# Two groups of mixing ahead, conditions read from SBUF, and the loops over the groups written out, in a mixed FFN with low-rank experts

## The chip, the cores and the metric

The kernel runs on one core of a Trainium2 chip. The metric is the device time of one execution in microseconds. Engines are named as in the profile: PE is TensorE, PEld its weight loads, DVE is VectorE, ACT is ScalarE, POOL is GpSimd, SP is SyncE; a q behind a name (POOLq, SPq, ACTq) is that engine's queue of instructions that are not compute, such as register loads and the issue of DMAs.

## The reference

With x as 64 batches of 32 channels by 512 steps, all in float32:

```python
W = weights[condition]                       # 64 of 16 matrices, 32x32
y = jnp.einsum('bct,bcd->bdt', x, W)         # the mixing; rows become 2048 x 512
base = y @ base_W.T                          # 512 x 512
logits = y @ gate_W.T                        # 28 experts
top_vals, top_idx = top_k(logits, 2); top_probs = softmax(top_vals)
h = einsum('nd,erd->ner', y, lora_A) * (gate_full * 2.0)[:, :, None]   # rank 8
out = x + base + einsum('ner,eor->no', h, lora_B)
```

`gate_full` is 28 wide, holds the two probabilities at the two best experts and is zero elsewhere.

## The kernel before, in words

The 2048 rows are 16 groups of 128 rows (four batches of 32 channels). For each group g, PE does five steps:

- `mix(g)`: the x tile (128 x 512, in `x_now`) times a block-diagonal 128 x 128 matrix in `blocks`, in four float32 matmuls that the profile counts as 8. The result, already transposed, goes to the PSUM tile `yT_ps`.
- `project(g)`: 12 matmuls of 252 columns into `hl_ps`: the 224 columns of the low-rank factors and the 28 logits.
- `base(g)`: 12 matmuls of 512 columns into `out_ps`.
- `turn(g)`: two transposes of the gated low-rank values, `gated`, into `gT_ps`.
- `lora(g)`: 6 matmuls of 512 columns that add the experts' part to `out_ps`.

Precision is kept by splitting every operand into a high part (ACT casts it, `..._hi`) and the rest (DVE or POOL subtracts, `..._lo`), and by three matmuls for each product: high by high, high by low, low by high. So `y_hi` (L259) and `y_lo` (L319) are made for each group, and once at the start the parts of `hl_w`, `base_w` and `lb`.

Between `project` and `turn` stand `top_two` (L322) and `gating` (L338): DVE finds the two best logits, ACT computes the ratio of the two probabilities (L267), and DVE builds the gate and multiplies it in (L355). `turned_hi` and `turned_lo` are the two parts of the transposed result, `finish` (L373) adds x to `out_ps` and writes `result`, which SP stores.

POOL places four 32 x 32 matrices in `blocks` for each group (`place`, L202). Which ones, it reads with a register load straight from the array `condition` in DRAM (L204). There is one `blocks`, one `x_now` and one `yT_ps`, so each of these steps waits for the one before it; ACT copies every x tile but the first from `x_all` to `x_now` (`stage`, L246).

The order of the work is written out by hand for each engine, with semaphores between the engines. Groups run in pairs in a loop on every engine (`Fori`), six turns of it, with the first pair and the last group written out. PE's order around the start is `mix(0)`, `project(0)`, three quarters of `base(0)`, `mix(1)`, the rest of `base(0)`; then for each g from 1: `turn(g-1)`, `project(g)`, `base(g)`, `mix(g+1)`, `lora(g-1)`. The last group is computed in two halves of 256 columns so that the first half can be stored while the second is computed. Before everything PE runs 8 matmuls on zeros (`WARM_UP`).

ACT's queue loads `x_now` with the first tile. SP's queue issues the mixing weights, `hl_w` in two parts, `base_w` in four with x tile 1 ahead of the last, `lb`, tiles 0, 2 and 3, and then in its loop one load and one store in turn.

## Time and profile before

| what | us |
|---|---|
| median of 3 runs (range) | 123.76 (123.46 to 124.36) |
| span of the profiled execution, first to last instruction | 120.8 |
| median less that span (the profiled execution's own time is not shown) | 2.96 |
| PE busy | 113.0, 94% of the span |
| DVE busy | 61.7, 51% |
| ACT busy | 36.5, 30% |
| POOL busy | 15.6, 13% |
| first `mix` starts | 8.04 |
| last VectorE instruction starts | 118.16 |

The shares are means over the whole span. They have to be read stretch by stretch: what an engine's idle time is worth depends on whether PE waits for it there. DMA moves 10.99 MB in all, most of it at the start, when the weights come in.

### The profile page before, as it was taken

Reading aid. Unit: us, or ns where it says so; the run is one execution under the profiler, and the core shown is the slowest. Engines: PE = TensorE matmul, PEld = TensorE weight load, DVE = VectorE, ACT = ScalarE, POOL = GpSimd, SP = SyncE. Lnnn points to the kernel's source line nnn. Section 1 sums busy time; section 2 is a strip of 40 time slices with the busy share of each in tenths; the row PEclk is TensorE's granted clock in tenths of the full one; section 3 lists DMA queues with packets and bytes.
Section 4 is the critical chain, followed back from the end, with each engine's and each line's share of the span. In section 5 each row is a group of like instructions: output and inputs, shape, how many; then the busy total and the mean of one; then the engine's idle time right before and its main releaser. Section 6 shows DMA issues by size and latency. Waiting matters only on the chain.

```text
span 120.8 us, 2403 instructions
## 1 busy us (share of the span) xinstructions
PE 113.0 (94%) x666; PEld 97.7 (81%) x666; DVE 61.7 (51%) x203; ACT 36.5 (30%) x89; POOL 15.6 (13%) x73
## 2 busy tenths in 40 slices
PE   5637999999999999999999999999999999999991
PEld 2136888898888888888988888888889888888990
DVE  1044748562745556373627455563736274555641
ACT  4226545141314141231413141412314131413110
POOL 3032420201102020202011020202020110200000
DMA  1996620031230505040221305040313210020204
GB/s 38 388 386 206 174 87 0 5 112 62 77 99 0 174 3 169 5 165 9 88 85 47 132 0 174 0 174 0 120 54 96 78 57 30 0 87 0 87 18 156
DMA packets 6404, 10.99 MB, mean 91 GB/s; under 512 B 672, under 2 KB 1440, under 8 KB 6400
## 3 DMA queue, kind: packets, MB, share of 16 engines
q1 hardware_dynamic: 6256, 10.68, 26.2%
q10 hardware_dynamic: 144, 0.26, 0.6%
q8 instruction: 2, 0.03, 0.1%
q14 instruction: 2, 0.02, 0.1%
HBM read 6.74 MB, written 4.19 MB: 91 GB/s over the span
## 4 chain that ended last, share of the span: by engine, by line
PE 91%; POOLq 4%; POOL 1%; issue 1%; ACT 0%; DVE 0%
PE out_ps L429 19%; PE out_ps L431 18%; PE out_ps L430 18%; PE yT_ps L444 13%; PE hl_ps L456 7%; PE hl_ps L463 6%; PE hl_ps L460 6%; POOLq L204 4%; PE gT_ps L491 3%; POOL blocks L214 1%; ACT y_hi L259 0%; DVE result L383 0%; POOL ident L222 0%; POOL ident L219 0%; POOLq L214 0%
## 5 line engine op out<-in xcount | busy, mean ns | idle before, releaser
L319 DVE TENSOR_TENSOR y_lo<-yT_ps,y_hi 128x512 fp32r<-128x512 f32 x16 | 11.1, 692 | 33.0 <-ACT y_hi L259 33.0
L429 PE MATMUL out_ps<-base_w_hi,y_hi 128*128 128x512 f32 (+1 forms) x68 | 26.2, 386 | 0.0
L431 PE MATMUL out_ps<-base_w_hi,y_lo 128*128 128x512 f32 (+1 forms) x68 | 25.7, 378 | 0.0
L430 PE MATMUL out_ps<-base_w_lo,y_hi 128*128 128x512 f32 (+1 forms) x68 | 25.6, 377 | 0.0
L214 POOL COPY blocks<-mix_w 32x32 f32 x64 | 13.2, 206 | 85.7 <-PE yT_ps L444 78.7
L259 ACT CAST y_hi<-yT_ps 128x512 fp32r<-128x512 f32 x16 | 9.4, 587 | 41.0 <-PE yT_ps L444 41.0
L444 PEld LDWEIGHTS yT_ps<-blocks,x_now 128*128 128x128 f32 x128 | 17.5, 199 | 5.2 <-issue 4.0
L444 PE MATMUL yT_ps<-blocks,x_now 128*128 128x128 f32 x128 | 17.8, 284 | 3.2 <-POOL blocks L214 3.2
L456 PE MATMUL hl_ps<-hl_w_hi,y_hi 128*128 128x252 f32 x64 | 17.8, 311 | 0.7 <-ACT y_hi L259 0.7
L460 PE MATMUL hl_ps<-hl_w_lo,y_hi 128*128 128x252 f32 x64 | 16.3, 287 | 0.0
L431 PEld LDWEIGHTS out_ps<-base_w_hi,y_lo 128*128 128x128 f32 x68 | 12.8, 188 | 2.7
L430 PEld LDWEIGHTS out_ps<-base_w_lo,y_hi 128*128 128x128 f32 x68 | 12.9, 190 | 1.8
L429 PEld LDWEIGHTS out_ps<-base_w_hi,y_hi 128*128 128x128 f32 x68 | 12.9, 190 | 1.7
L429 PE MATMUL out_ps<-lb_hi,gT_hi 112*128 112x512 f32 (+1 forms) x34 | 14.1, 414 | 0.0
L456 PEld LDWEIGHTS hl_ps<-hl_w_hi,y_hi 128*128 128x128 f32 x64 | 12.6, 196 | 1.0 <-ACT y_hi L259 1.0
L431 PE MATMUL out_ps<-lb_hi,gT_lo 112*128 112x512 f32 (+1 forms) x34 | 13.0, 382 | 0.0
L430 PE MATMUL out_ps<-lb_lo,gT_hi 112*128 112x512 f32 (+1 forms) x34 | 12.9, 380 | 0.0
L460 PEld LDWEIGHTS hl_ps<-hl_w_lo,y_hi 128*128 128x128 f32 x64 | 12.7, 198 | 0.0
L373 DVE TENSOR_TENSOR result<-out_ps,x_all 128x512 f32<-128x512 f32 x15 | 10.4, 691 | 3.0 <-PE out_ps L431 2.8
L278 ACT CAST gT_hi<-gT_ps 112x256 fp32r<-112x256 f32 x16 | 6.0, 373 | 16.4 <-PE gT_ps L491 16.4
L463 PE MATMUL hl_ps<-hl_w_hi,y_lo 128*128 128x252 f32 x64 | 10.5, 288 | 0.0
L267 ACT ACTIVATE ratio<-top 128x1 f32<-128x1 f32 x16 | 4.7, 294 | 16.8 <-DVE top L331 16.8
(39 smaller groups left out, 108.2 us busy)
## 6 DMA issues: line engine op xcount, KB each, us to landing
x_all<-x SPq DMA_DIRECT2D x16, 256.0 KB, 2.6
out<-result SPq DMA_DIRECT2D x15, 256.0 KB, 2.0
base_w<-base_wT SPq DMA_DIRECT2D x4, 256.0 KB, 4.8
hl_w<-hl_wT SPq DMA_DIRECT2D x2, 252.0 KB, 4.2
lb<-lora_b SPq DMA_DIRECT2D x1, 448.0 KB, 6.7
x_now<-x ACTq DMA_DIRECT2D x1, 256.0 KB, 4.0
mix_w<-mix_weights SPq DMA_DIRECT2D x1, 256.0 KB, 3.8
out<-result SPq DMA_DIRECT2D x2, 128.0 KB, 1.7
```

The lines of the kernel that those rows point to most:

```text
L214: last = nc.gpsimd.tensor_copy(blocks[own, own], mix_w[own, bass.ds(pick, 1), :].rearrange("p a d -> p (a d)"))
L259: nc.scalar.copy(y_hi[odd][:], yT_ps[:]).then_inc(y_hi_ready, 1)
L278: nc.scalar.copy(gT_hi[0:EK], gT_ps[0:EK, :, 0:P]).then_inc(gT_hi_ready, 1)
L319: nc.vector.tensor_tensor(y_lo[odd][:], yT_ps[:], y_hi[odd][:].bitcast(F32), ALU.subtract).then_inc(y_lo_ready, 1)
L373: nc.vector.tensor_tensor(result[:, odd, :], out_ps[odd][:], x_all[:, bass.ds(g, 1), :].rearrange("p a t -> p (a t)"), ALU.add).then_inc(r ...
L429: nc.tensor.matmul(dst, hi, w_hi, start=start, stop=False)
L430: nc.tensor.matmul(dst, hi, w_lo, start=False, stop=False)
L431: return nc.tensor.matmul(dst, lo, w_hi, start=False, stop=stop)
L444: last = nc.tensor.matmul(yT_ps[:, k, :], x_now[:, k * P:(k + 1) * P], blocks[:], start=True, stop=True)
L456: nc.tensor.matmul(hl_ps[:, 0:HL], y_hi[odd][:, k, :], hl_w_hi[:, k, :], start=(k == 0), stop=False)
L460: nc.tensor.matmul(hl_ps[:, 0:HL], y_hi[odd][:, k, :], hl_w_lo[:, k, :], start=False, stop=False)
L463: last = nc.tensor.matmul(hl_ps[:, 0:HL], y_lo[odd][:, k, :], hl_w_hi[:, k, :], start=False, stop=(k == TC - 1))
```

## The change

- Every loop over the groups is written out on every engine, with constants in the waits instead of registers. Each load and each store has a semaphore of its own.
- `mix` runs two groups ahead instead of one. For this there are two `yT_ps` tiles, three `y_hi` and three `y_lo` tiles (`Y_BUFS`) and four `blocks` (`BLOCK_BUFS`); `mix` reads its x tile from `x_all`, and `x_now` and `stage` are gone. A new semaphore, `based`, says when the `y` tiles of a group are free. PE's order in the steady part is `project(g)`, `base(g)`, `lora(g-1)`, `mix(g+2)`, `turn(g)`.
- The conditions of all groups come to SBUF with one DMA of 64 integers (`cond`), and the registers are loaded from there. For group 0, DVE places two of the four matrices and POOL the other two.
- ACT's queue issues that DMA and x tiles 0, 1 and 2; SP's the weights, tile 3, `lb` and then tiles 4 to 15 without a wait, before its first store.
- Within `project` and `base` the matmuls with low parts of the weights come last. POOL makes the low parts of `base_w` for k = 0 and 1, DVE for 2 and 3 (before, DVE made 0 to 2 and POOL 3). `hl_w` is split in two pieces, not four.

```diff
+        cond = sb("cond", [1, GROUPS * BATCHES], I32)
-        x_now = sb("x_now", [P, T])
-        blocks = sb("blocks", [P, P])
+        blocks = sb("blocks", [P, BLOCK_BUFS, P])
-        yT_ps = ps("yT_ps", [P, TC, P])
+        yT_ps = [ps(f"yT_ps{i}", [P, TC, P]) for i in range(2)]
...
             for k in range(TC):
-                if k == TC - 1:
-                    load(0, 1)
                 sp.dma_start(base_w[:, k, :], base_v[:, k, :]).then_inc(base_w_loaded[k], 16)
+            load_x(3)
             sp.dma_start(lb[0:EK], lora_b_v).then_inc(lb_loaded, 16)
-            load(0, 0)
-            for g in range(2, AHEAD):
-                load(g // 2, g % 2)
-            with sp.Fori(0, (GROUPS - AHEAD) // 2) as half:
-                load(half + AHEAD // 2, 0)
-                store(half, 0)
-                load(half + AHEAD // 2, 1)
-                store(half, 1)
+            for g in range(4, GROUPS):
+                load_x(g)
+            for g in range(LAST):
+                store(g)
...
-                pool.load(pick_regs, cond_g[bass.ds(g, 1), :])
+            def place(g, b0):
+                pool.load(pick_regs, cond[0:1, g * BATCHES:(g + 1) * BATCHES])
...
+                if g >= BLOCK_BUFS:
+                    pool.wait_ge(mixed, g - BLOCK_BUFS + 1)
...
+            pool.wait_ge(cond_loaded, 16)
+            place(0, 2)
+            place(1, 0)
+            place(2, 0)
+            pool.wait_ge(blocks_placed, 3)
+            for k in range(POOL_LO):
+                pool.wait_ge(base_w_hi_ready, k + 1)
+                nc.gpsimd.tensor_tensor(base_w_lo[:, k, :], base_w[:, k, :], base_w_hi[:, k, :].bitcast(F32),
+                                        ALU.subtract).then_inc(base_w_lo_pool_ready, 1)
...
-            act.dma_start(x_now[:], x_g[0]).then_inc(x_now_loaded, 16)
+            act.dma_start(cond[:], cond_row).then_inc(cond_loaded, 16)
+            for g in range(3):
+                act.dma_start(x_all[:, g, :], x_g[g]).then_inc(x_loaded[g], 16)
...
+            hl_w_split(0)
+            mixed_hi(0)
+            hl_w_split(1)
+            mixed_hi(1)
+            for k in range(TC):
+                base_w_split(k)
+            mixed_hi(2)
             gate_ratio(0)
...
+            for g in range(1, GROUPS):
+                gate_ratio(g)
+                if g + 2 < GROUPS:
+                    mixed_hi(g + 2)
+                turned_hi(g)
...
+            for b in range(2):
+                own = slice(b * C, (b + 1) * C)
+                last = nc.vector.tensor_copy(blocks[own, 0, own],
+                                             mix_w[own, bass.ds(picks[b], 1), :].rearrange("p a d -> p (a d)"))
+            last.then_inc(first_placed, 1)
+            hl_w_split(0)
+            mixed_lo(0)
+            hl_w_split(1)
+            mixed_lo(1)
             top_two(0)
+            base_w_split(2)
             gating(0)
+            base_w_split(3)
+            mixed_lo(2)
...
             mix(0)
-            project(0, 0)
-            base(0, 0, 0, TC - 1)
             mix(1)
-            base(0, 0, TC - 1, TC)
+            project(0)
+            mix(2)
+            base(0, 0)
+            turn(0)
+            for g in range(1, LAST):
+                project(g)
+                if g > 1:
+                    pe.wait_ge(result_ready, g - 1)
+                base(g, g % 2)
+                lora(g - 1, (g - 1) % 2)
+                if g + 2 < GROUPS:
+                    mix(g + 2)
+                turn(g)
```

PE's order at the start of the program, with what each instruction waits for. Before, from the first `mix` (L444) over `project` (L456 on) to the end of its first part:

```order
L444 MATMUL yT_ps<-blocks,x_now 128x128 [waits blocks_placed,x_now_loaded]
L444 MATMUL yT_ps<-blocks,x_now 128x128 x3
L456 MATMUL hl_ps<-hl_w_hi,y_hi 128x252 [waits hl_w_hi_ready,y_hi_ready]
L460 MATMUL hl_ps<-hl_w_lo,y_hi 128x252 [waits hl_w_lo_ready]
L456 MATMUL hl_ps<-hl_w_hi,y_hi 128x252 [waits hl_w_hi_ready]
```

The change, from its first `mix` (L393) to `project` (L405 on), with the tiles' numbers:

```order
L393 MATMUL yT_ps0<-blocks,x_all 128x128 [waits first_placed,blocks_placed,x_loaded0]
L393 MATMUL yT_ps0<-blocks,x_all 128x128 x3
L393 MATMUL yT_ps1<-blocks,x_all 128x128 [waits blocks_placed,x_loaded1]
L393 MATMUL yT_ps1<-blocks,x_all 128x128 x3
L405 MATMUL hl_ps<-hl_w_hi,y_hi0 128x252 [waits hl_w_hi_ready,y_hi_ready]
```

`mix` of group 1 has moved ahead of `project` of group 0.

ACT's order in the change, from the casts of `base_w` (L249) to the ratio of group 0:

```order
L249 CAST base_w_hi<-base_w 128x512 [waits base_w_loaded2]
L249 CAST base_w_hi<-base_w 128x512 [waits base_w_loaded3]
L223 CAST y_hi<-yT_ps 128x512 [waits mixed]
L230 ACTIVATE ratio<-top 128x1 [waits top_ready]
L233 CAST top_atf<-top_at 128x2 [waits top_at_ready]
```

The same place before, where the copy to `x_now` (L251) stands between the casts and the ratio:

```order
L289 CAST base_w_hi<-base_w 128x512 [waits base_w_loaded3]
L251 COPY x_now<-x_all 128x512 [waits mixed,x_loaded1]
L267 ACTIVATE ratio<-top 128x1 [waits top_ready]
L270 CAST top_atf<-top_at 128x2 [waits top_at_ready]
L259 CAST y_hi<-yT_ps 128x512 [waits mixed]
```

The ratio of group 0 now stands behind a cast of `y_hi`, that of group 2, where it stood ahead of the one of group 1.

DVE's order in the change, from `top_two(0)` to the last split of `base_w` (L342):

```order
L288 MAX_INDEX top_at<-top,logit 128x8 [waits top_ready]
L342 TENSOR_TENSOR base_w_lo<-base_w,base_w_hi 128x512 [waits base_w_hi_ready]
L294 TENSOR_SCALAR halfsum<-ratio 128x1 [waits ratio_ready,expert_ready]
L297 TENSOR_SCALAR second<-expert,top_atf,ratio 128x28 [waits top_atf_ready]
L300 RECIPROCAL norm<-halfsum 128x1 [waits halfsum_ready]
L302 SCALAR_TENSOR_TENSOR gate<-expert,top_atf,second 128x28 [waits second_ready]
L308 SCALAR_TENSOR_TENSOR gated<-hl_ps,norm,gate 128x224 [waits gate_ready,norm_ready]
L342 TENSOR_TENSOR base_w_lo<-base_w,base_w_hi 128x512 [waits base_w_hi_ready]
```

Before, DVE's splits of `base_w` all stood ahead of `top_two(0)`; now one stands in the middle of it and one behind `gating(0)`.

## Rows read from the trace of the kernel before

**Rows 1.** The page: span, and part 1, busy us (share) and instructions of PE.

```profile
span 120.8 us, 2403 instructions
...
PE 113.0 (94%) x666; PEld 97.7 (81%) x666; DVE 61.7 (51%) x203; ACT 36.5 (30%) x89; POOL 15.6 (13%) x73
```

**Rows 2.** Windows: stretch, its length, busy us (count) by engine, clock, DMA.

```profile
30.00:100.00 70.00, 70.00 (x424) 61.48 (x423) 37.91 (x128) 21.05 (x55) 8.67 (x43) 1.00 0.24 79
```

**Rows 3.** The chain of waits, later part: start us, us, what.

```profile
28.56 0.89 PE yT_ps L444 x8
...
108.37 0.89 PE yT_ps L444 x8
...
118.16 0.42 DVE result L383
```

**Rows 4.** The chain of waits at the start.

```profile
1.82 2.64 POOLq L204
...
4.49 1.87 POOLq L204
...
8.04 2.06 PE yT_ps L444 x8
```

**Rows 5.** The page, part 6: DMA issues, KB each, median us from issue to landing.

```profile
base_w<-base_wT SPq DMA_DIRECT2D x4, 256.0 KB, 4.8
...
x_now<-x ACTq DMA_DIRECT2D x1, 256.0 KB, 4.0
mix_w<-mix_weights SPq DMA_DIRECT2D x1, 256.0 KB, 3.8
out<-result SPq DMA_DIRECT2D x2, 128.0 KB, 1.7
```

**Rows 6.** Order of time, start: start us, us, instruction, [idle before it <- releaser].

```profile
0.82 0.40 ACTq L244 DMA_DIRECT2D x_now<-x  x1
...
1.27 3.60 PE L509 MATMUL gT_ps<-idle 128*128 128x512 bf16 x8 [1.27 <-DVE idle L313]
...
10.76 0.58 PE L456 MATMUL hl_ps<-hl_w_hi,y_hi 128*128 128x252 f32 x1 [0.68 <-ACT y_hi L259]
...
13.48 0.61 PE L429 MATMUL out_ps<-base_w_hi,y_hi 128*128 128x512 f32 x1
...
13.72 0.19 DVE L325 COPY logit<-hl_ps 128x28 f32<-128x28 f32 x1 [0.49 <-PE hl_ps L463]
13.91 0.41 PE L430 MATMUL out_ps<-base_w_lo,y_hi 128*128 128x512 f32 x1
...
14.16 0.39 PE L431 MATMUL out_ps<-base_w_hi,y_lo 128*128 128x512 f32 x1
...
14.39 0.39 PE L429 MATMUL out_ps<-base_w_hi,y_hi 128*128 128x512 f32 x1
...
15.53 0.45 DVE L355 SCALAR_TENSOR_TENSOR gated<-hl_ps,norm,gate 128x224 f32<-128x224 f32 x1
...
17.36 0.38 PE L491 MATMUL gT_ps<-ident,gated 128*112 128x128 f32 x2
```

**Rows 7.** Windows again; the last two numbers are DMA share and GB/s.

```profile
2.50:3.00 0.50, 0.50 (x3) 0.20 (x2) 0.00 (x0) 0.03 (x1) 0.00 (x0) 1.00 0.39 152
```

**Rows 8.** The page, part 2: GB/s in 40 slices of 3.02 us.

```profile
GB/s 38 388 386 206 174 87 0 5 112 62 77 99 0 174 3 169 5 165 9 88 85 47 132 0 174 0 174 0 120 54 96 78 57 30 0 87 0 87 18 156
```

**Rows 9.** Line 204: register loads of the values, ns min/median/max, first and last start.

```profile
L204 POOLq TENSOR_LOAD <-condition x16: 511/512/1873, 4.5 to 97.9; - x16
```

**Rows 10.** Groups by line and shape: count, busy us, mean ns of one, idle before.

```profile
L289 ACT CAST base_w_hi<-base_w 128x512 fp32r<-128x512 f32 x4 | 2.2, 619 | 0.0
L396 DVE TENSOR_TENSOR base_w_lo<-base_w,base_w_hi 128x512 fp32r<-128x512 f32 x3 | 1.9, 684 | 0.0
...
L235 POOL TENSOR_TENSOR base_w_lo<-base_w,base_w_hi 128x512 fp32r<-128x512 f32 x1 | 1.4, 1445 | 1.7 <-ACT base_w_hi L289 1.7
```

**Rows 11.** The page, part 3: one of two instruction queues; packets, MB, share.

```profile
q8 instruction: 2, 0.03, 0.1%
```

More of the change, by code:

```diff
@@ L172, in _, with load_x, load_hl, store @@
-            sp.dma_start(mix_w[:], mix_weights).then_inc(mix_w_loaded, 16)
-            for n in range(2):
+            def load_x(g):
+                sp.dma_start(x_all[:, g, :], x_g[g]).then_inc(x_loaded[g], 16)
+            def load_hl(n):
                 half_k = slice(n * TC // 2, (n + 1) * TC // 2)
                 sp.dma_start(hl_w[:, half_k, :], hl_v[:, half_k, :]).then_inc(hl_w_loaded[n], 16)
+            def store(g):
+                sp.wait_ge(result_ready, g + 1)
+                sp.dma_start(out_g[g], result[g % 2][:]).then_inc(stored[g], 16)
@@ L352, in gating @@
                 dve.wait_ge(gate_ready, g + 1)
[L353 removed]
+                if g > 0:
                     dve.wait_ge(turned, g)
@@ L403, in _ @@
                                     ).then_inc(lb_lo_ready, 1)
-            def pair(half):
-                for odd in (0, 1):
-                    g = 2 * half + 1 + odd
-                    turned_lo(g - 1)
-                    top_two(g)
-                    gating(g)
-                    mixed_lo(g + 1, odd)
-                    finish(half, odd)
-            pair(0)
-            with dve.Fori(1, PAIRS) as half:
-                pair(half)
-            turned_lo(GROUPS - 2)
-            top_two(GROUPS - 1)
@@ L419, in _ @@
-            gating(GROUPS - 1)
-            turned_lo(GROUPS - 1)
-            finish(GROUPS // 2 - 1, 0)
-            for n in range(2):
-                finish_part(n)
+            turned_lo(0)
+            for g in range(1, GROUPS):
+                top_two(g)
+                gating(g)
+                if g < LAST:
+                    finish(g - 1)
+                    if g + 2 < GROUPS:
+                        mixed_lo(g + 2)
+                    turned_lo(g)
+                else:
+                    turned_lo(g)
+                    finish(g - 1)
@@ L425, in _ @@
+            finish_part(0, 1, left)
+            finish_part(1, 2, right)
         @block.tensor
         def _(pe):
-            def three(dst, hi, lo, w_hi, w_lo, start, stop):
-                nc.tensor.matmul(dst, hi, w_hi, start=start, stop=False)
-                nc.tensor.matmul(dst, hi, w_lo, start=False, stop=False)
-                return nc.tensor.matmul(dst, lo, w_hi, start=False, stop=stop)
             def mix(g):
-                if isinstance(g, int) and g == 0:
-                    pe.wait_ge(x_now_loaded, 16)
-                else:
-                    pe.wait_ge(x_staged, g)
+                pe.wait_ge(x_loaded[g], 16)
@@ L439, in mix @@
                 pe.wait_ge(blocks_placed, g + 1)
-                if not isinstance(g, int) or g > 0:
-                    pe.wait_ge(y_hi_ready, g)
-                    pe.wait_ge(y_lo_ready, g)
+                if g == 0:
+                    pe.wait_ge(first_placed, 1)
+                if g > 1:
+                    pe.wait_ge(y_lo_ready, g - 1)
                 for k in range(TC):
-                    last = nc.tensor.matmul(yT_ps[:, k, :], x_now[:, k * P:(k + 1) * P], blocks[:],
-                                            start=True, stop=True)
+                    last = nc.tensor.matmul(yT_ps[g % 2][:, k, :], x_all[:, g, k * P:(k + 1) * P],
+                                            blocks[:, g % BLOCK_BUFS, :], start=True, stop=True)
@@ L461, in project @@
                 pe.wait_ge(y_lo_ready, g + 1)
                 for k in range(TC):
-                    last = nc.tensor.matmul(hl_ps[:, 0:HL], y_lo[odd][:, k, :], hl_w_hi[:, k, :], start=False,
+                    nc.tensor.matmul(hl_ps[:, 0:HL], y_lo[i][:, k, :], hl_w_hi[:, k, :], start=False, stop=False)
+                for k in range(TC):
+                    if g == 0 and k % 2 == 0:
+                        pe.wait_ge(hl_w_lo_ready, k // 2 + 1)
+                    last = nc.tensor.matmul(hl_ps[:, 0:HL], y_hi[i][:, k, :], hl_w_lo[:, k, :], start=False,
```

275 lines of the change are left out of this document (115 added, 160 removed).

## The prediction

> **What bounds the kernel now.** I read the page first, then the chain of waits, then the start and the steady part in order of time. The page gives a span of 120.8 us with TensorE (PE) busy for 94% of it [rows 1]. Between 30 and 100 us PE is busy for 70.00 of 70 us, and the `mix` of one group follows that of the group before at a constant distance: from 28.56 to 108.37 there are 12 of them, so 79.81 / 12 = 6.65 us a group [rows 2, 3]. Nothing there waits, although VectorE, ScalarE and GpSimd show long idle times: those are engines waiting for PE. Whatever lets them run further ahead in the steady part is worth nothing as long as PE's instructions stay the same, and they do: 16 of each step, only in another order.
>
> What is left is the ends. At the end the last piece of VectorE starts at 118.16, and the span ends 2.6 us later, with the stores [rows 1, 3]; the order of the last steps is not changed. At the start PE does nothing useful until 8.04. The chain [rows 4] says why: GpSimd's queue reads the conditions from DRAM into registers, first the table's address (2.64 us), then the values (1.87 us), and is through at 6.36; four copies into `blocks` follow, and PE's first `mix` starts at 8.04. The weights and the x tile were not the reason: the mix weights were issued at 0.82 and landed 3.8 us later, at 4.6, `x_now` at 4.8 [rows 5].
>
> The start is also slow. The granted clock is shown as 1.00 everywhere, but the matmuls tell another story [rows 4, 6]: eight warm-up matmuls of 512 columns take 3.60 us, 0.43 or so each; the two at 13.48 and 13.91 are again 0.43 apart; those at 14.16 and 14.39 are 0.23 apart. So PE runs at the lower of its two levels (1.2 GHz) until about 13.9 and then at 2.4 GHz. It had worked from 1.27 to 4.87, been idle for 3.2 us, and then worked from 8.04 on with one gap of 0.66 us (8.04 + 2.06 to 10.76, the wait for `y_hi` of group 0). A `mix` costs 2.06 us at the lower level and 0.89 at the upper [rows 3, 4].
>
> **The change, part by part.**
>
> *Conditions through SBUF.* Out go 2.64 + 1.87 = 4.51 us of register loads. In come a DMA of 256 bytes, issued at 0.82, and one register load from SBUF on each of GpSimd and VectorE. Neither is in the trace. The DMA lies between the fastest landing (1.7 us, a store) and that of `x_now` (4.0 us) [rows 5]: it lands at 2.5 to 4.8. In the half microsecond from 2.5 to 3.0 the DMA engines, idle for most of the time before, begin to move data [rows 7, 8], and this transfer is first in its queue, so I take 3.0. The load lies between the fastest reading of the values from DRAM (0.51 us) and the first one (1.87) [rows 4, 9]; I take 0.9, since this one also has to be the first. Together 3.9 (3.0 to 6.7), which is under the 4.6 of the mix weights: from now on the weights and x decide.
>
> *Placing group 0 on two engines.* Before, four copies took from 6.36 to about 7.9. With two on each engine I take half, 0.8 us after the weights' landing: 5.4.
>
> *x tile 0 behind the conditions on ScalarE's queue.* It is issued one issue (0.4 us) later than `x_now` was at 0.82 [rows 6], so it lands at about 1.25 + 4.0 = 5.25; with the share that tiles 1 and 2 and the first weights take of 388 GB/s (0.68 us for each 256 KB) [rows 8], up to 6.6. I take the first `mix` at 5.6, 2.4 us earlier than 8.04 (5.3 to 7.4). The weights lose a share too: eight transfers of 262 KB and two of 258 KB make 2.6 MB, at 388 GB/s 6.7 us after 2.8, so the last of `base_w` lands near 10.0. ScalarE gets to its cast at 11.7 (below), so this is hidden; if ScalarE were faster, that landing would be next.
>
> The Trainium skill (DMA: Bandwidth & Descriptors, Issuing engines are not separate DMA queues) says that a second issuing engine only saves issue time, because all transfers share the same 16 DMA engines. By it tile 0 on ScalarE's queue saves just the issues of the weights ahead of it, about 0.4 us each, and the weights are delayed by the bytes of x; my sum is the same by that rule, since `x_now` was on this queue already.
>
> *`mix` two groups ahead.* `mix(1)` now stands before `project(0)`, and `mix(2)` before `base(0)`. `mix(1)` fills the 0.66 us gap in which PE waited for `y_hi` of group 0. The copies of `x_all` to `x_now` go (ScalarE, off the path), as does the second load of tile 0.
>
> *The head of PE, step by step*, with the lower level until 11.5 (5.9 us after PE starts, as in 8.04 to 13.9): `mix(0)` from 5.6; `mix(1)` from 7.4, when GpSimd has placed its block; `project(0)` from 9.2 and, at the 2.7 us that it took from 10.76 to 13.48 (less 0.2 for its first matmul), to 11.7; `mix(2)` at 0.89 to 12.6; eight of the twelve matmuls of `base(0)` at 0.23 to 14.4. ScalarE turns `y_hi(1)` out at 10.05 and then casts `base_w` four times at 0.55 (4 casts in 2.2 us) [rows 10], to 12.25, in time. The low parts of `base_w`: GpSimd makes k = 0 and 1 (1.45 us each) [rows 10] from 10.6 to 13.55, in time. k = 2 and 3 are VectorE's. k = 3 is behind `gating(0)`, and this is **the new wait**: `gating(0)` needs the ratio from ScalarE, which is queued behind the cast of `y_hi(2)`, which waits for `mix(2)`. So 12.8 + 0.6 + 0.3 = 13.7 for the ratio, 1.4 us of gating (of the 2.26 us from 13.72 to 15.53 + 0.45 [rows 6] the later part), 0.69 for the split [rows 10]: 15.8. PE would have wanted it at 15.1: a stall of 0.7 or 0.8 us. `base(0)` ends and the first `turn` starts at 16.1.
>
> Before, the first `turn` started at 17.36 [rows 6], with `mix(2)` (0.89) still to do. After it both kernels hold PE without a gap. So the change is 16.1 - (17.36 + 0.89) = **-2.15 us**.
>
> *Steady part.* The price is 0 on paper: VectorE's `turned_lo` now stands behind `finish` and `mixed_lo`. Counted from the end of `lora(g-1)` it is done at most 2.9 us later (`mix` 0.89, the cast of `y_hi` 0.6, two VectorE pieces of at most 0.7 each), and `lora(g)` wants it after 5.2 us (6.65 less the 6 matmuls of `lora` at 0.23); the cover is 2.3 us. `gated` has the 18 matmuls of `base` and `lora` (4.1 us) against the 2.26 us of its chain. Twelve loads of x are issued at once by SP, behind all weights and ahead of the first store, which comes only at about 23 us, when 6.5 MB at 388 GB/s (17 us) are through.
>
> *Loops unrolled.* Gains nothing that a row shows, as 6.65 us holds within and across the loop's turns. What it may cost is the fourth case below.
>
> The sum is against the profiled execution: 120.8 of span, and 3.0 around it if it was like the median of 123.76 (its own time is not shown). 123.8 - 2.15 = **121.6**.
>
> **The rivals.**
>
> *1. The clock rises sooner (0.20).* PE's warm-up now ends 0.7 us, not 3.2 us, before the first `mix`. For it: the rise at 13.9 came after work with gaps of only 0.66 us. Against: we see one rise alone. With the upper level from about 7 us, `mix(2)` ends at 10.7, but ScalarE's casts keep `y_hi(2)` until 12.1, the ratio 12.4, `gated` 13.8, the split 14.5: `turn` at 14.75, -3.5, so 120.3.
>
> *2. The start or the clock is late (0.25).* Lower level until 14 as now: `mix(2)` ends at 13.5, the same chain gives `turn` at 16.85, -1.4, so 122.4. Conditions at their upper bound (6.7) or x at 6.6: the first `mix` at 7.4, and all of it 1 to 1.8 later: up to 123.2. Either alone lies about at the bound to no change.
>
> The Trainium skill (TensorE: Matmul & The Clock Gate, Part 1) has the lower rate as the resting state, released by activity, at a point that varies from run to run. That speaks for both 1 and 2; the trace agrees that work came first.
>
> *3. Slower: instruction fetches (0.07).* The unrolled program has to be brought in while the DMA engines are full (up to about 20 us). Before, instruction queues moved 2 packets each [rows 11]. If PE runs dry at such a fetch it waits at least the fastest landing, 1.7 us, more likely the 4.0 of a full queue. One eats the gain; from two on (3.4 - 2.15 = +1.3, 125.0 or more, three 126.7 and up) it is slower. Against: the long straight stretches before show no such gap. [...]
>
> *4. Nothing happens (0.03).* The register load from SBUF costs as much as both before: 123.8.
>
> **The numbers.** My case has 0.45; the time is 121.6. 80% of the chance lies from 119.9 (case 1 and a better start) to 122.9 (case 2 without its end). A measurement of this kernel tells 1%, 1.24 us, from no change: the bound is 122.5. My case, case 1 and a third of case 2 are under it, 0.73; the rest of case 2, case 4 and a single fetch are within 1%, 0.20; slower 0.07.
>
> **What would show it.** First `mix` near 5.6, released by x tile 0 or the placing and not by a register load; PE's first 0.23 us distance near 11.5; no gap between `mix(0)` and `project(0)`; one gap of 0.7 us ahead of the last two `base(0)` matmuls, released by VectorE's split; `mix` to `mix` still 6.65 us; 2.6 us after the last VectorE start. It would be wrong through a later first `mix`, a half clock beyond 12, or any PE gap after 17 us.

## The result

| device time, us | before | after |
|---|---|---|
| median (range, executions) | 123.72 (123.46 to 124.36, 4) | 119.32 (118.94 to 120.22, 4) |
| ratio of the times | | 0.9631 (95% interval 0.9569 to 0.9692) |
| span of the profiled execution | 120.8 | 117.3 |
| its own time | not shown | 119.14 |

The change makes the kernel 4.4 us or 3.6% faster by the medians, 3.7% by the ratio. Here and below medians and ranges count every execution, while ratios leave out those over 1.5% above the fastest of the same kernel. The prediction had the direction right and the size wrong: it said 121.6 with 119.9 as the lower end, and 119.32 lies outside.

The page of the changed kernel, in the parts that answer to [rows 1, 5, 11]:

```profile
span 117.3 us, 2039 instructions
PE 112.3 (96%) x666; PEld 97.0 (83%) x666; DVE 61.3 (52%) x202; ACT 27.4 (23%) x72; POOL 18.6 (16%) x72
...
q8 instruction: 5, 0.08, 0.3%
q14 instruction: 4, 0.03, 0.1%
...
base_w<-base_wT SPq DMA_DIRECT2D x4, 256.0 KB, 6.9
x_all<-x ACTq DMA_DIRECT2D x3, 256.0 KB, 5.6
...
mix_w<-mix_weights SPq DMA_DIRECT2D x1, 256.0 KB, 2.9
```

PE has the same 666 matmuls and almost the same busy time; what has gone is time in which it was idle or slow. The parts of `base_w` take 6.9 us from issue to landing instead of 4.8, now that three x tiles come in beside them; in a later run with tile 2 behind half of them it was 5.4.

Its start in order of time, the engines picked out, to be held against [rows 6]:

```profile
1.19 3.60 PE L462 MATMUL gT_ps<-idle 128*128 128x512 bf16 x8 [1.19 <-DVE idle L270]
4.97 2.08 PE L393 MATMUL yT_ps<-blocks,x_all 128*128 128x128 f32 x8 [0.18 <-DMA x_all<-x]
7.29 1.16 PE L393 MATMUL yT_ps<-blocks,x_all 128*128 128x128 f32 x8 [0.23 <-DMA x_all<-x]
8.20 0.84 PE L405 MATMUL hl_ps<-hl_w_hi,y_hi 128*128 128x252 f32 x4
...
11.01 0.62 ACT L249 CAST base_w_hi<-base_w 128x512 fp32r<-128x512 f32 x1 [0.23 <-DMA base_w<-base_wT]
11.53 0.58 ACT L223 CAST y_hi<-yT_ps 128x512 fp32r<-128x512 f32 x1
12.01 0.30 ACT L230 ACTIVATE ratio<-top 128x1 f32<-128x1 f32 x1
...
12.41 0.15 DVE L294 TENSOR_SCALAR halfsum<-ratio 128x1 f32<-128x1 f32 x1 [0.85 <-ACT ratio L230]
13.53 0.68 DVE L342 TENSOR_TENSOR base_w_lo<-base_w,base_w_hi 128x512 fp32r<-128x512 f32 x1
...
14.27 0.50 PE L431 MATMUL out_ps<-base_w_lo,y_hi 128*128 128x512 f32 x1 [0.76 <-DVE base_w_lo L342]
14.61 0.38 PE L442 MATMUL gT_ps<-ident,gated 128*112 128x128 f32 x2
```

The first `mix` starts at 4.97 (before: 8.04), 0.18 us after the warm-up, and is released by x tile 0. It still takes the 2.08 us of the lower clock level; the second one takes 1.16, so the upper level began near 7.2. Then the chain that was forecast as the new wait: `y_hi` of group 2, the ratio, `halfsum`, the gating, the split of the last part of `base_w`, and 0.76 us in which PE waits. At 14.61 stands the first `turn`, with `mix(2)` already done. Before, it was 17.36 with 0.89 to come, which is 18.25. The difference is 3.64 us. Later, in the chain of waits of the changed kernel [rows 3]:

```profile
3.64 7.35 DMA base_w<-base_wT
11.01 0.62 ACT base_w_hi L249
...
20.55 0.89 PE yT_ps L393 x8
...
100.53 0.89 PE yT_ps L393 x8
...
114.75 0.42 DVE result L330
```

The chain now begins with the landing of the last part of `base_w`. From 20.55 to 100.53 there are 12 groups, 6.665 us each (before 6.65), and the last VectorE piece starts 2.55 us before the end (before 2.64). The sum closes: -3.64 at the start, +0.23 over the 15 groups, -0.09 at the end make -3.5, the difference of the spans.

### The profile page after: what moved, and what is told of

Same layout as the page of the kernel before. It is cut to its first block, busy times and chain, and to the rows that moved or that the text cites. A ratio compares the mean times of both kernels' runs of the same rounds, so it can differ in the third digit from the quotient of the medians.

```text
span 117.3 us, 2039 instructions
## 1 busy us (share of the span) xinstructions
PE 112.3 (96%) x666; PEld 97.0 (83%) x666; DVE 61.3 (52%) x202; ACT 27.4 (23%) x72; POOL 18.6 (16%) x72
## 4 chain that ended last, share of the span: by engine, by line
PE 86%; DMA 6%; SPq 2%; DVE 2%; ACT 1%; issue 0%; DVEq 0%
PE out_ps L431 12%; PE out_ps L421 12%; PE out_ps L423 12%; PE yT_ps L393 10%; PE out_ps L452 6%; PE out_ps L456 6%; PE out_ps L454 6%; DMA base_w<-base_wT 6%; PE hl_ps L405 6%; PE hl_ps L408 6%; PE hl_ps L412 6%; PE gT_ps L442 3%; SPq L160 1%; SPq L150 1%; ACT base_w_hi L249 1%; DVE base_w_lo L342 1%
## 5 line engine op out<-in xcount | busy, mean ns | idle before, releaser
L187 POOL COPY blocks<-mix_w 32x32 f32 x62 | 14.6, 236 | 53.9 <-PE yT_ps L393 48.7
L393 PEld LDWEIGHTS yT_ps<-blocks,x_all 128*128 128x128 f32 x128 | 17.4, 200 | 2.7 <-DMA x_all<-x 1.6
L431 PE MATMUL out_ps<-base_w_lo,y_hi 128*128 128x512 f32 (+1 forms) x68 | 17.9, 383 | 0.8 <-DVE base_w_lo L342 0.8
L393 PE MATMUL yT_ps<-blocks,x_all 128*128 128x128 f32 x128 | 18.0, 286 | 0.4 <-DMA x_all<-x 0.4
L452 PE MATMUL out_ps<-lb_hi,gT_hi 112*128 112x512 f32 (+1 forms) x34 | 13.1, 384 | 0.0
L456 PE MATMUL out_ps<-lb_hi,gT_lo 112*128 112x512 f32 (+1 forms) x34 | 12.9, 381 | 0.0
L405 PE MATMUL hl_ps<-hl_w_hi,y_hi 128*128 128x252 f32 x64 | 11.6, 302 | 0.0
L412 PE MATMUL hl_ps<-hl_w_lo,y_hi 128*128 128x252 f32 x64 | 10.0, 278 | 0.0
L405 PEld LDWEIGHTS hl_ps<-hl_w_hi,y_hi 128*128 128x128 f32 x64 | 8.7, 190 | 0.1
L412 PEld LDWEIGHTS hl_ps<-hl_w_lo,y_hi 128*128 128x128 f32 x64 | 8.6, 188 | 0.0
L408 PEld LDWEIGHTS hl_ps<-hl_w_hi,y_lo 128*128 128x128 f32 x64 | 8.6, 188 | 0.0
```

The source lines that it names most:

```text
L187: last = nc.gpsimd.tensor_copy(blocks[own, g % BLOCK_BUFS, own], mix_w[own, bass.ds(picks[b], 1), :].rearrange("p a d -> p (a d)"))
L393: last = nc.tensor.matmul(yT_ps[g % 2][:, k, :], x_all[:, g, k * P:(k + 1) * P], blocks[:, g % BLOCK_BUFS, :], start=True, stop=True)
L405: nc.tensor.matmul(hl_ps[:, 0:HL], y_hi[i][:, k, :], hl_w_hi[:, k, :], start=(k == 0), stop=False)
L408: nc.tensor.matmul(hl_ps[:, 0:HL], y_lo[i][:, k, :], hl_w_hi[:, k, :], start=False, stop=False)
L412: last = nc.tensor.matmul(hl_ps[:, 0:HL], y_hi[i][:, k, :], hl_w_lo[:, k, :], start=False, stop=(k == TC - 1))
L431: last = nc.tensor.matmul(out_ps[bank][:, cols], y_hi[i][:, k, :], base_w_lo[:, k, cols], start=False, stop=False)
```

## The experiments

Two questions were open. Why did the start save 3.6 us and not 2.15, and why did the medians fall by 4.4 us when the spans fell by 3.5? Every result below is given beside the kernel before on the same chip, whose median was 123.56 to 124.41. The diffs are against the kernel before or the changed kernel, as said.

**The loops alone.** Before, with all five loops over groups as written-out code.

```diff
-            with pe.Fori(1, PAIRS) as half:
+            for half in range(1, PAIRS):
```

> The kernel before with its five loops over the groups written out and nothing else changed. Theory 1 (all of the gain is PE's earlier and faster start): same time as before within 0.3 us, 123.7; first mix at 8.0, lower clock level until about 13.9, 6.65 us a group, and about 3 us between span and device time, as before. Rival 2 (the loops cost time outside the span): span 120.8, but device time less span is 1.9 instead of 3.0, so 122.6. Rival 3 (instruction fetches stall a straight program): gaps of 1.7 us or more on PE after 17 us, 125 or more.

Measured: 123.79 (122.59 to 124.72, 10 executions) against 124.41, ratio 0.9938 (0.989 to 0.9987). That is 0.6 us by the medians and at most 1.4 by the interval, which just leaves out no change; no row of its profile shows where it would come from. It is no source of 3.6 us. The instruction queues move five packets each (before two [rows 11]) and PE shows no gap for them. Its span was 122.1 and its own time 123.87: only 1.77 us lie around the span.

**The conditions alone.** Before, with one DMA of the 64 conditions to SBUF, ahead of `x_now` on ScalarE's queue.

```diff
-                pool.load(pick_regs, cond_g[bass.ds(g, 1), :])
+                pool.load(pick_regs, cond[0:1, bass.ds(g * BATCHES, BATCHES)])
...
+            pool.wait_ge(cond_loaded, 16)
...
+            act.dma_start(cond[:], cond_row).then_inc(cond_loaded, 16)
```

> The kernel before with one part of the change alone: the conditions come to SBUF by a DMA ahead of x_now on ScalarE's queue, and GpSimd loads its registers from there; loops, order and buffers stay. The first mix starts near 5.3 in either theory (placing is released by the mix weights). Theory 1 (a short idle time behind the warm-up lets the clock rise soon): PE's matmuls reach the upper level by about 7.5, the first turn is at 13.4 instead of 17.36, time 119.7. Rival (the clock rises 5.9 us after the first mix, as before): upper level from 11.2, first turn near 14.6, 121.0. Rival 2 (register loads from DRAM cost time outside the span): device time less span falls from 3.0 to 1.9, and the time is 1.1 us below either.

Measured: 118.39 (118.16 to 120.04, 4) against 124.41, ratio 0.9506 (0.9427 to 0.9584). This one part brings all of the gain and, by the medians, more. PE's first real work and what follows it, in order of time:

```profile
1.25 3.59 PE L513 MATMUL gT_ps<-idle 128*128 128x512 bf16 x8 [1.25 <-DVE idle L317]
5.10 1.24 PE L448 MATMUL yT_ps<-blocks,x_now 128*128 128x128 f32 x8 [0.26 <-DMA x_now<-x]
7.20 0.38 PE L460 MATMUL hl_ps<-hl_w_hi,y_hi 128*128 128x252 f32 x1 [0.86 <-ACT y_hi L263]
...
12.79 0.40 PE L495 MATMUL gT_ps<-ident,gated 128*112 128x128 f32 x2
```

The first `mix` takes 1.24 us, so the clock rose within it. The price is the gap of 0.86 before `project(0)`, which the change fills. `turn(0)` at 12.79 with `mix(2)` to come (13.68) is 0.93 us better than the changed kernel's 14.61. Both were run again on another chip, to see whether that stands.

> The changed kernel once more, so that the others of this call have it on the same chip: 119.3, first mix near 5.0, turn of group 0 near 14.6, about 1.9 us between span and device time.

> The kernel before with the conditions through SBUF alone, on the same chip as the changed kernel. Theory 1 (the rest of the change costs time at the start: x tiles 1 and 2 ahead of base_w, and the split of base_w behind gating): about 0.9 us under the changed kernel, 118.4. Rival (its first result was the clock rising early by chance): within 0.3 us of the changed kernel.

The changed kernel came to 119.6 (118.73 to 122.15, 6), ratio 0.963 (0.9571 to 0.969); the conditions alone to 119.0 (118.41 to 120.82, 6), ratio 0.9584 (0.952 to 0.9648). The intervals overlap, so the times don't separate them. The profiles repeat the difference: `turn(0)` at 14.81 against 13.01 + 0.89, spans 117.6 and 116.4. The stall for the last split was 1.05 us in this profile of the changed kernel.

**The clock alone.** Before, with 16 warm-up matmuls instead of 8: nothing comes earlier, PE is only busy until just ahead of the first `mix`.

> The kernel before with 16 warm-up matmuls on zeros instead of 8. The first mix stays at 8.04. Theory 1 (PE's work just ahead of the first mix decides the clock): the warm-up itself reaches the upper level, ends near 7, and mix and project of group 0 run at 0.23 us per 512 columns from the start; first turn near 14.8, 121.2. Rival (only the work from the first mix on counts): lower level until about 13.9 and 123.7.

Measured: 120.9 (120.36 to 123.04, 4) against 124.41, ratio 0.9706 (0.9629 to 0.9784), so 3.5 us.

```profile
1.28 5.86 PE L509 MATMUL gT_ps<-idle 128*128 128x512 bf16 x16 [1.28 <-DVE idle L313]
7.95 1.13 PE L444 MATMUL yT_ps<-blocks,x_now 128*128 128x128 f32 x8 [0.81 <-POOL blocks L214]
...
14.96 0.38 PE L491 MATMUL gT_ps<-ident,gated 128*112 128x128 f32 x2
```

Sixteen matmuls take 5.86 us where eight take 3.60 [rows 6]: the clock rises during the warm-up and is still up at the first `mix`, which takes 1.13 us and not 2.06. In the profile of before, eight of them end with no rise, and after the pause of 3.2 us it comes only at 13.9. Read with the previous experiment, the gain splits: 3.5 us from the clock and, from 14.96 to 12.79, 2.2 us from starting earlier; together 5.7 of the 6.0 measured.

The other way round, the changed kernel with one warm-up matmul instead of 8:

> The changed kernel with 1 warm-up matmul instead of 8. The first mix stays at 5.0. Theory 1: without work ahead of it the clock rises only about 5.9 us after the first mix, near 10.9; first turn near 16.1 instead of 14.61, 120.8. Rival (the earlier start or the missing gap of 0.66 us raises the clock, whatever stands before): 119.3, upper level from 7.3 as with 8.

Measured: 119.89 (119.52 to 120.34, 4), ratio 0.9638 (0.9575 to 0.9701). Neither number was met.

```profile
1.19 0.61 PE L462 MATMUL gT_ps<-idle 128*128 128x512 bf16 x1 [1.19 <-DVE idle L270]
5.02 3.78 PE L393 MATMUL yT_ps<-blocks,x_all 128*128 128x128 f32 x16 [3.22 <-DMA x_all<-x]
8.45 1.14 PE L405 MATMUL hl_ps<-hl_w_hi,y_hi 128*128 128x252 f32 x4
9.43 0.63 PE L408 MATMUL hl_ps<-hl_w_hi,y_lo 128*128 128x252 f32 x4
...
14.95 0.38 PE L442 MATMUL gT_ps<-ident,gated 128*112 128x128 f32 x2
```

The four matmuls of 252 columns from 8.45 on still lie 0.25 us apart and those from 9.43 on 0.12. So without warm-up the upper level comes near 9.4, 4.4 us after the first `mix`, against 2.3 with it. With the same pause ahead of the first `mix` as in the kernel before, the rise took 4.4 us and not the 5.9 that the prediction carried over. One difference is that no gap follows here, where before PE waited 0.66 us for `y_hi` behind `mix(0)`; but a profile further down has no such gap either and rises only 5.6 us after PE takes up work again, so a late rise does not need the gap. The later rise costs only 0.34 us at `turn(0)`. The likely reason, which was not tested by itself, is that x tile 1, the casts and the gating hold PE there anyway: the stall for the last split is 0.65 us where it was 0.76.

**Register loads back to DRAM.** The changed kernel, loading the values from DRAM again and still waiting for the DMA.

```diff
-                pool.load(pick_regs, cond[0:1, g * BATCHES:(g + 1) * BATCHES])
+                pool.load(pick_regs, cond_row[0:1, g * BATCHES:(g + 1) * BATCHES])
...
-            dve.load(pick_regs, cond[0:1, 0:BATCHES])
+            dve.load(pick_regs, cond_row[0:1, 0:BATCHES])
```

> The changed kernel with one part undone: GpSimd and VectorE load their registers from the conditions in DRAM (the DMA of the conditions to SBUF still runs and is waited for, but is not read). Theory 1 (the conditions carry the whole gain): first mix near 8, an idle time of 3 us behind the warm-up and with it a clock that rises 4 to 6 us after the first mix; the time is back at 123 to 124.5. Rival (mixing two groups ahead and the written-out loops carry part of it): 121.5 or less.

Measured: 128.13 (127.38 to 129.29, 4) against 124.2, ratio 1.0328 (1.0237 to 1.042): slower than the kernel before. The register loads of GpSimd, ns min, median and max, with first and last start:

```profile
L178 POOLq TENSOR_LOAD <-condition_ptr x16: 858/898/4550, 2.1 to 77.1; - x16
L178 POOLq TENSOR_LOAD <-condition x16: 499/499/1552, 6.6 to 78.1; - x16
```

And PE in order of time:

```profile
9.08 2.04 PE L393 MATMUL yT_ps<-blocks,x_all 128*128 128x128 f32 x8 [4.36 <-POOL blocks L187]
14.51 2.05 PE L393 MATMUL yT_ps<-blocks,x_all 128*128 128x128 f32 x8 [3.39 <-POOL blocks L187]
```

The table's address alone takes up to 4.55 us, the first one at 2.1, in a stretch in which the DMA engines fill up (306 GB/s from 2.0 to 6.5). In the changed kernel the same loads from SBUF are these:

```profile
L178 POOLq TENSOR_LOAD <-cond x16: 313/542/578, 2.1 to 68.6; - x16
```

Mixing two groups ahead puts two pairs of such loads ahead of `project(0)`: PE waits 4.36 and 3.39 us for `blocks`. The conditions in SBUF pay without the rest of the change; the rest does not pay without them.

**The new wait.** The changed kernel with the last split ahead of `gating(0)`.

```diff
-            gating(0)
             base_w_split(3)
+            gating(0)
```

> The changed kernel with two lines exchanged: VectorE makes the last low part of base_w ahead of gating(0), not behind it. Theory 1 (that wait is the 0.76 us stall, and ScalarE's late ratio keeps gating back only while VectorE has other work): low part at 12.4, gated at 13.6, turn at 13.6 instead of 14.61; 1.0 us under the changed kernel. Rival (gated itself then comes later and takes the wait's place, as it moves behind a split of 0.7 us): turn at 14.3 or later, at most 0.3 us gained.

Measured: 120.04 (119.32 to 120.8, 6) against 119.6 for the changed kernel on the same chip; a miss. One reason was x tile 1, which landed late in this execution (the second `mix` at 8.00 after a wait of 1.42). The other is in the splits, ns min, median and max:

```profile
L207 POOL TENSOR_TENSOR base_w_lo<-base_w,base_w_hi x2: 1291/1522/1753, 10.5 to 11.7; 128x512 fp32r<-128x512 f32 x2
L342 DVE TENSOR_TENSOR base_w_lo<-base_w,base_w_hi x2: 921/1350/1778, 11.4 to 12.2; 128x512 fp32r<-128x512 f32 x2
```

VectorE's two splits took 0.92 and 1.78 us where one takes 0.68 alone. The order in time fits one waiting for the other in turn: GpSimd's first ends at 10.45 + 1.29 = 11.74 and VectorE's first, asked for at 11.37, ends 0.55 later, at 12.29; GpSimd's second then ends at 11.69 + 1.75 = 13.44, and VectorE's second, asked for at 12.21, ends 0.55 after that, at 13.99. The Trainium skill (SBUF — State Buffer, SBUF: two separate sides) says that the two engines share a port pair that is an exclusive lock, held for a whole instruction, which binds a VectorE operation with two SBUF inputs against a GpSimd one that reads SBUF. The trace agrees: each split's extra time (0.23 and 1.09 us on VectorE, 0.47 on GpSimd, over 0.69 and 1.28 alone) is within 0.14 us of what was left of the other engine's.

The wait can also be made shorter from ScalarE's side: the ratio ahead of the last cast of `base_w` and of `y_hi(2)`, and then also x tile 2 behind the second part of `base_w`.

> The changed kernel with ScalarE's ratio of group 0 moved ahead of the last cast of base_w and of the cast of y_hi(2). Theory 1 (the ratio queued behind y_hi(2) is what makes the last split of base_w late): VectorE's gating starts near 11.5 instead of 12.4, its last split ends near 13.5, after GpSimd's splits are over, turn of group 0 near 13.9 instead of 14.6 to 14.8; 0.7 us under the changed kernel (118.9 where that has 119.6). Rival (gating beside GpSimd's splits is slowed down, as a split was): turn at 14.5 or later, no gain.

> As the run before, and x tile 2 moves from ScalarE's queue to SyncE's, behind the second part of base_w. Theory 1 (x tile 2 takes bandwidth from tile 1 and the weights, which is what made PE wait 0.2 us for tile 1, once 1.4 us): tile 1 lands by 7.0, no wait for it, the last part of base_w as before; 0.2 to 0.5 us under the run before, 118.5. Rival (tile 2 is then late for mix(2) near 9.6): PE waits there, and nothing is gained.

Measured: 118.85 (118.48 to 120.23, 6), ratio 0.9618 (0.9551 to 0.9686), and 118.94 (118.44 to 120.95, 6), ratio 0.9628 (0.9551 to 0.9705), against 124.26. `turn(0)` came at 13.96 and 13.91, but PE's stall stayed at 0.74 and 0.75: the gating now ran beside GpSimd's second split, and the small operation `second` (128 x 28) took 1.20 us instead of 0.29. The earlier `turn(0)` is not the edits' alone: the upper level also came sooner in both profiles, in the first of them by the first `mix`, which took 1.16 us and not 2.08. Neither version is separated from the changed kernel by its time, and the second edit brought nothing on top of the first.

**Which queue loads x.** The changed kernel, x tiles 0 to 2 on SyncE's queue between the weights.

```diff
+            load_x(0)
             load_hl(0)
+            load_x(1)
             load_hl(1)
+            load_x(2)
```

> The changed kernel with x tiles 0, 1 and 2 on SyncE's queue (mix weights, tile 0, first half of hl_w, tile 1, second half, tile 2, base_w) instead of ScalarE's. Theory 1 (the transfers share the same engines whatever the queue, so that order and bytes decide): tile 0 lands near 5.0 and the first mix starts within 0.2 us of 5.0; later issues of base_w (three issues, 1.3 us) are hidden behind full DMA engines; same time as the changed kernel within 0.4 us. Rival (the second queue is worth its 1.3 us of issue): base_w lands 1 us later, and the time is 0.7 us more or worse.

Measured: 119.1 (118.89 to 119.73, 4) against 124.26, ratio 0.9624 (0.9544 to 0.9703), the ratio of the changed kernel. The first `mix` is 0.4 us earlier (4.58, with no gap behind the warm-up), `turn(0)` is at 14.65, where the changed kernel has 14.61 and 14.81. The second queue is worth nothing that the time shows.

**Whose contention it is.** All four splits on VectorE, none on GpSimd, ahead of `gating(0)`; one execution.

> The changed kernel with all four low parts of base_w made by VectorE ahead of gating(0), none by GpSimd. Theory 1 (VectorE and GpSimd slow one another down where both work on SBUF operands; a split took VectorE 0.68 us alone and 0.92 and 1.78 us beside GpSimd's): all four take 0.68 to 0.70 us each, and gating starts at about 13.5. Rival (the full DMA engines slow VectorE down): splits stay at 0.9 us and more.

Measured: 118.75. The four splits took 0.69 us each while the DMA engines were as full as in the experiment with the slow splits (298 GB/s from 10 to 14 us, there 272). So it was GpSimd and not the DMA traffic that slowed VectorE. With this, one version was put together: one split on GpSimd, three on VectorE ahead of `gating(0)`, and x on SyncE's queue by the edit shown above, which the code below leaves out.

```diff
-        POOL_LO = 2
+        POOL_LO = 1
...
-            base_w_split(2)
+            for k in range(POOL_LO, TC):
+                base_w_split(k)
             gating(0)
-            base_w_split(3)
```

> The changed kernel with two parts mended: GpSimd makes only the low part k = 0 of base_w, VectorE the other three ahead of gating(0), so that the two hardly work at once; and x tiles 0 to 2 are on SyncE's queue between the weights. Theory 1 (VectorE and GpSimd slowing one another, and the split behind gating, are what the changed kernel loses): VectorE's splits take 0.7 us each, gated at 13.5 or sooner, turn of group 0 near 13.4; 118.0 to 118.3, 1.2 us under the changed kernel. Rival (something else takes over, the casts of base_w or x tile 2): turn at 14.2 or later, 118.8 or more.

> The changed kernel on the same chip, for the comparison with the run before: 119.3 to 119.6.

Measured: 118.42 (118.0 to 118.54, 6) against 123.56, ratio 0.9552 (0.9505 to 0.9599); the changed kernel on the same chip 119.67 (118.42 to 122.19, 6), ratio 0.9624 (0.9561 to 0.9686). Five of the six executions of the changed kernel lie above the highest of this version and one at its middle, but the intervals of the ratios overlap: that this version is better is likely and not shown. VectorE and PE of this version in order of time:

```profile
10.36 2.34 DVE L343 TENSOR_TENSOR base_w_lo<-base_w,base_w_hi 128x512 fp32r<-128x512 f32 x3
...
12.29 1.08 PE L432 MATMUL out_ps<-base_w_lo,y_hi 128*128 128x512 f32 x4
...
13.96 0.40 PE L443 MATMUL gT_ps<-ident,gated 128*112 128x128 f32 x2 [0.58 <-DVE gated L309]
```

The stall inside `base(0)` is gone; what is late next is `gated`, by 0.58 us. The forecast `turn(0)` near 13.4 was missed: one of the three splits took 1.13 us, since GpSimd's only one still ran beside it. The version is clear of the kernel before and level with the conditions alone. Which of its two parts brings how much is open.

The profile of the changed kernel on this chip is that of its slowest execution, 122.19, and shows how it can lose most of its gain. The second row is the page's granted clock in 40 slices of 3.01 us.

```profile
4.89 1.16 PE L393 MATMUL yT_ps<-blocks,x_all 128*128 128x128 f32 x8 [0.51 <-DMA x_all<-x]
8.47 2.08 PE L393 MATMUL yT_ps<-blocks,x_all 128*128 128x128 f32 x8 [2.42 <-DMA x_all<-x]
...
PEclk9975699999999999999999999999999999999999
```

The clock was at the upper level in the first `mix`. Then x tile 1 came late, PE was idle for 2.42 us, and the second `mix` ran at the lower level. The granted clock is 0.50 from 7.3 to 14.1, and PE, once it worked again at 8.47, went on without a gap until it rose 5.6 us later. In the kernel with the conditions alone no x tile stands between `mix(0)` and `project(0)`. With x on SyncE's queue, all ten executions of two versions lie between 118.0 and 119.73, where the changed kernel's sixteen reach 122.19; that the order on one queue keeps tile 1 from coming late is argued from this and was not tested.

**What the kernel before does from one execution to the next.** Two more profiles of it, unchanged.

> The kernel before once more, for its own time beside its span and for the moment at which PE's clock rises. Theory 1 (the profile of before was one in which the clock rose early; some 2 us lie between span and device time): device time less span 1.8 to 2.0; the rise anywhere from 14 to 17 us, and the span 121 to 123 with it. Rival (before has 3 us around its span, and its head is steady): device time less span 2.9, rise near 13.9.

> The same as the run before, for a second draw of the moment at which the clock rises: theory 1 has it differ between runs by a microsecond or more, with the same order of work and the same first mix at 8.0 to 8.1; the rival has it the same within 0.3 us.

Measured: 123.93 with a span of 122.0, and 123.11 with a span of 121.2. PE in order of time, the first:

```profile
8.84 1.98 PE L444 MATMUL yT_ps<-blocks,x_now 128*128 128x128 f32 x8 [3.98 <-POOL blocks L214]
...
15.50 0.51 PE L429 MATMUL out_ps<-base_w_hi,y_hi 128*128 128x512 f32 x1
15.85 0.39 PE L430 MATMUL out_ps<-base_w_lo,y_hi 128*128 128x512 f32 x1
```

The second:

```profile
8.49 2.05 PE L444 MATMUL yT_ps<-blocks,x_now 128*128 128x128 f32 x8 [3.96 <-POOL blocks L214]
...
13.93 0.57 PE L429 MATMUL out_ps<-base_w_hi,y_hi 128*128 128x512 f32 x1
14.34 0.39 PE L430 MATMUL out_ps<-base_w_lo,y_hi 128*128 128x512 f32 x1
```

The first `mix` starts at 8.49 or 8.84 (8.04 in the profile of before), and the matmuls come to 0.23 us apart from 15.7 and 14.3 on (13.9 there; about 16.5 with the loops written out). The page's granted clock of the second:

```profile
PEclk9975699999999999999999999999999999999999
```

Its eight warm-up matmuls take 3.25 us, not 3.60, so the last ones already ran at the upper level. In the pause of 3.96 us the granted clock fell, to 0.50 from 7.5 on, and the first `mix` took 2.05 us. In the first of the two it fell at 8.9, as the first `mix` began.

Over 46 other executions of the kernel before, the span was 120.7 to 123.5 with a median of 122.15, and only one was shorter than the 120.8 of the profile that the prediction read. Between a span and its own execution's time lie 1.73 to 2.15 us, over all kernels, and 1.86 to 2.15 with a median of 1.98 for the kernel before.

## Why the prediction missed, point by point

**Right: where.** Only the start moves. The steady part was forecast at 6.65 us a group and measured at 6.665 (0.2 us in all, which the prediction had as 0); the tail was forecast at 2.6 us and came at 2.55. The loops were costed at nothing; written out alone they gave 0.6 us (0.1 to 1.4), which no row shows. Rival 3 (slower through instruction fetches) found no gap to stand on.

**Right: what starts first.** The forecast was 5.6, by x tile 0 or the placing; it is 4.97, by x tile 0. The terms were each a little too dear. The first load of the conditions begins at 2.1, so they had landed by then (forecast 3.0); a load from SBUF takes 0.58 us at most (0.9); the mix weights land 2.9 us after their issue (3.8). The last of `base_w` lands at 11.01 and not near 10.0: it was called "hidden" and next in line, and ScalarE does wait 0.23 us for it.

**Right: the new wait.** It stands at the matmul named, is released by the split named, and takes 0.76 us (forecast 0.7 or 0.8; 1.05 in a second profile). It stands ahead of the last matmul of `base(0)` and not of the last two. There is no gap between `mix(0)` and `project(0)` but 0.23 us for x tile 1, inside the mixing. What the sum left out is that VectorE and GpSimd hold each other up; it cost 0.07 us here (a split of 0.76 instead of 0.69), and 1.1 in the version with the splits moved.

**Wrong: the clock in the step "the head of PE".** That step held the lower level for 5.9 us after the first `mix`, to 11.5. It was taken from one execution in which PE had been idle for 3.2 us. In the changed kernel PE is idle for 0.18 us, and the rise comes 2.3 us after the first `mix`, near 7.2. This is the mechanism of rival 1, which had 0.20 and said `turn` at 14.75; measured, 14.61. Its time of 120.3 was still too high, by the base of the sum (below). That the rise came just near the 7 us of that rival is partly luck: with the same warm-up the first `mix` took 2.08, 2.08 and 1.16 us in three profiles of the changed kernel. The step's own 16.1 is 1.5 us too late; by the working of rival 1, 1.35 of it are the clock; the rest are small terms that came out cheaper. The experiment with 16 warm-up matmuls shows the size: PE kept at work until just before the first `mix`, and nothing else changed, gives 3.5 us. And the pause by itself brings the clock down: 2.42 us of idle time did it in one profile of the changed kernel, 3.96 in one of the kernel before. The argument against rival 1, "we see one rise alone", was an argument for a wider range and not for the dearer value: the one rise in view came after just the pause that the change takes out.

The Trainium skill (TensorE: Matmul & The Clock Gate, Part 1) has the lower rate as what the engine falls back to without activity, and a point of release that differs from run to run. The trace agrees with both: the granted clock fell to 0.50 in the pauses of 2.42 and 3.96 us, with work almost up to the first `mix` the upper level was there at 7.2 or sooner, and in three profiles of the kernel before it came at 13.9, 14.3 and 15.7.

**Wrong: the base of the sum.** The last step added 3.0 us around the span "if it was like the median". They are 1.98 at the median for this kernel, so by an estimate from these the profiled execution of before took 120.8 + 1.98 = 122.8, 0.9 us under the median: one with an early rise and an early first `mix`. The 3.0 was larger than any of the later ones, but there was no second value then. Counted against the profiled execution of the changed kernel, the error is 121.65 - 119.14 = 2.5 us: 1.5 from the head of PE, nearly all of it the clock, and 1.2 from the base (3.0 against the 1.84 of this execution), less 0.14 by which the steady part and the end, taken together, came out dearer than forecast.

So the 4.4 us between the medians are 3.5 between the two profiles and about 0.9 because the kernel before is usually later than its profile. Worked out by cause, from the clock and the earlier start: the conditions through SBUF bring 6.0 on one chip and 5.2 on another (118.39 and 119.0 against 124.41 and 124.2), and in the profiles the rest of the change gives some of it back. There it fills the gap of 0.86 us before `project(0)` and opens the stall of 0.76 and the 0.23 for x tile 1; the lower level within the first `mix` was 0.84 us longer (2.08 against 1.24).

**Open.** In the kernel before, the pause of 3.2 us brings the clock down or keeps it down. How much the gap of 0.66 behind `mix(0)` adds is not settled: from PE's new start to the rise there were 4.4 and 5.6 us without such a gap (one warm-up matmul; the execution of 122.19) and 5.8 to 8.5 with it (four profiles with the order of before), while the conditions alone kept a gap of 0.86 and were at the upper level already. What decides, from one execution to the next, whether the clock rises within the warm-up (3.19 us for it, then 1.16 for the first `mix`), within the first `mix` (1.24 and 1.68) or behind it (2.08) was not settled: PE's first matmul starts at 1.19 or 1.25 in all of them. How much of the 0.6 us between the changed kernel and the conditions alone is this chance is open too, since the intervals overlap. Why x tile 1 is waited for 0.23 us in one execution, 1.42 in another and 2.42 in a third was not found. Mixing two groups ahead was not run without the rest of the change.

## What to carry over

Before a duration from the head of a program goes into a sum, ask what the engine had done just before it: a warm-up that ended 3.2 us before the first real matmul left the clock low for 5.9 us of it, and one that reached to within 0.8 us was worth 3.5 us here. The same holds for a transfer that comes late behind the first work: 2.42 us of waiting cost the changed kernel its upper level again. A register load from DRAM on the starting path belongs in SBUF, by one small DMA. And a sum is made against several executions, each with its own time beside its span: one profile was by estimate 0.9 us off its kernel's median, as much as the effect that one wants to tell.

## What the runs showed of the hardware

- A register load from DRAM has an address part and a value part, 0.86 to 4.55 us and 0.50 to 1.55 us on GpSimd in the version that loaded from DRAM, the longest at the start under heavy DMA traffic; from SBUF it is one part of 0.31 to 0.58 us.
- VectorE and GpSimd hold each other up in elementwise work on SBUF: a split of 0.68 us took 1.78, and an operation of 28 columns took 1.20 in place of 0.29.
- Written-out code raised the packets of an instruction queue from two to four or five, with no gap on PE.
- TensorE's clock fell to the lower level in idle times of 2.42 and 3.96 us, and stayed at the upper one over 0.81, 0.86 and 1.42. After the same warm-up, begun at 1.2 to 1.3, and with PE at work again within 0.6 us, it rose anywhere from the warm-up's end to 7.2.
- The granted clock of the page reads 1.00 or 9 tenths in stretches where the 512-column matmuls are 0.43 us apart, the lower level; it shows 5 tenths only in the profiles in which the clock had been up before and fell. The distance of like matmuls is the better reading [rows 6, 7].
